# Attention maxima: two score banks become one buffer of 1024 columns with one VectorE reduction

## The edit

The two maxima banks become one buffer of 1024 columns across two banks. Both matmuls of a tile wait until the whole of the tile before has been read, and one semaphore increment follows the second. VectorE reads the 1024 columns in one reduction, which writes the negated maximum directly; the reduction that combined the two halves is gone. The transposed maxima still use the start of the same memory. The buffer count is as before: one tile's maxima are in PSUM at a time.

```diff
-        max_ps = [room.ps(f"max{n}", [P, 512]) for n in range(HALVES)]
+        max_ps = room.ps("max", [P, SEQ])
-        turned_ps = max_ps[0][:].bitcast(BF16)[:, 0:P]
+        turned_ps = max_ps[:, 0:512].bitcast(BF16)[:, 0:P]
...
                         if t == 0:
                             pe.wait_ge(q_in[head.slot], head.slot_at(16 * STACK_DMAS))
                             pe.wait_ge(k_in[head.slot], head.slot_at(16 * STACK_DMAS))
+                            pe.wait_ge(shift_ready, head.at(1, 0))
+                        pe.wait_ge(max_read, head.at(TILES, t))
                         for half in range(HALVES):
-                            if t == 0 and half == 0:
-                                pe.wait_ge(shift_ready, head.at(1, 0))
-
-                            pe.wait_ge(max_read, head.at(TILES * HALVES, max(0, t * HALVES + half - HALVES + 1)))
-                            pe.matmul(max_ps[half][:], q_stack[head.slot][0:STACK, t * P:(t + 1) * P],
-                                      k_stack[head.slot][0:STACK, half * 512:(half + 1) * 512],
-                                      start=True, stop=True).then_inc(max_full[half], 1)
+                            mm = pe.matmul(max_ps[:, half * 512:(half + 1) * 512],
+                                           q_stack[head.slot][0:STACK, t * P:(t + 1) * P],
+                                           k_stack[head.slot][0:STACK, half * 512:(half + 1) * 512],
+                                           start=True, stop=True)
+                        mm.then_inc(max_full, 1)
...
                     def read_max(head, t):
-                        for half in range(HALVES):
-                            vec.wait_ge(max_full[half], head.at(TILES, t + 1))
-                            vec.tensor_reduce(half_max[:, t, half:half + 1], max_ps[half][:], X_AXIS,
-                                              ALU.max).then_inc(max_read, 1)
+                        vec.wait_ge(max_full, head.at(TILES, t + 1))
+                        vec.tensor_reduce(q_max[:, t:t + 1], max_ps[:], X_AXIS, ALU.max,
+                                          negate=True).then_inc(max_read, 1)
 
                     def split_max():
-                        vec.wait_ge(max_read, maxima.at(TILES * HALVES, TILES * HALVES))
-                        vec.tensor_reduce(q_max[:], half_max[:], X_AXIS, ALU.max, negate=True).then_inc(vec_step, step.one())
+                        vec.wait_ge(max_read, maxima.at(TILES, TILES))
                         for part in range(SPLITS):
-                            step.wait()
+                            if part:
+                                step.wait()
```

More of the change, by code:

```diff
@@ L1633, in stage_attention @@
         prob = [sb(f"prob{n}", [P, TILES, SEQ]) for n in range(2)]
-        half_max, q_max = sb("half_max", [P, TILES, HALVES]), sb("q_max", [P, TILES])
+        q_max = sb("q_max", [P, TILES])
         max_cols = sb("max_cols", [P, P], BF16)
@@ L1649, in stage_attention @@
         q_in, k_in = [sem(f"q_in{n}") for n in range(SLOTS)], [sem(f"k_in{n}") for n in range(SLOTS)]
-        max_full = [sem(f"max_full{n}") for n in range(HALVES)]
-        max_read, max_split, max_turned, shift_ready = (
-            sem("max_read"), sem("max_split"), sem("max_turned"), sem("shift_ready"))
+        max_full, max_read, max_split, max_turned, shift_ready = (
+            sem("max_full"), sem("max_read"), sem("max_split"), sem("max_turned"), sem("shift_ready"))
         score_full, prob_ready = sem("score_full"), sem("prob_ready")
```

## The computation

```python
q = _lin(xn, Wq, bq).reshape(b, n, H, HD) / np.sqrt(HD)
k = _lin(xn, Wk, bk).reshape(b, n, H, HD)
score = jax.nn.softmax(jnp.einsum('bihd,bjhd->bhij', q, k), axis=-1)
v = _lin(xn, Wv, bv).reshape(b, n, R, HD)
out = jnp.einsum('bhij,bjrd->bihrd', score, v)
qv = _lin(xn, Wqv, bqv).reshape(b, n, H, 1, QK) / np.sqrt(QK)
qv = jnp.broadcast_to(qv, (b, n, H, R, QK))
comp = jnp.concatenate([qv, out], axis=-1) @ Ws.T + bs
comp = jax.nn.softmax(comp, axis=3)
out = (comp * out).sum(axis=3).reshape(b, n, DIM)
```

## Baseline

| | before |
|---|---|
| measured time, median of 3 runs | 3635.78 us (3634.4 to 3636.08) |
| profiled execution, span | 3635.0 us |
| PE (TensorE matmul) busy | 3205.5 us, 88% |
| DVE (VectorE) busy | 2314.9 us, 64% |
| ACT (ScalarE) busy | 1318.0 us, 36% |
| POOL (GpSimd) busy | 582.3 us, 16% |
| from 2200 to 2600 us, inside the attention: PE busy | 399.76 of 400.00 us |
| the same stretch: DVE busy | 257.80 us |
| the same stretch: granted TensorE clock | 1.00 |
| maxima matmuls (L1795), weight loads (PEld) waiting for the reduction L1897, 2020 to 3440 us | 22.0 us, 54 times, 0.4 at most |
| VectorE waiting for maxima matmuls L1795, whole span | 420.2 us, 380 times |

### Profiler output for the unedited kernel

One profiled execution on the slowest core, in us unless ns is written; L12 is line 12 of the kernel. 1 busy time (PEld: TensorE's weight loads), 2 busy tenths in 40 slices (PEclk: granted clock), 3 DMA queues, 4 the chain that ended last, 5 costly groups with the idle time before them and its releaser, 6 DMA issues. The chain is left out here.

```text
span 3635.0 us, 54594 instructions
## 1 busy us (share of the span) xinstructions
PE 3205.5 (88%) x18592; PEld 2606.8 (72%) x18592; DVE 2314.9 (64%) x4929; ACT 1318.0 (36%) x1827; POOL 582.3 (16%) x563
## 2 busy tenths in 40 slices
PE   4998957999999999955589999999999999995776
PEld 2777745777777777734458888888888888885665
DVE  4776556666556666558666666666666666636776
ACT  1444433232222222212334444444444444433443
POOL 0111120000000000014201221111111122223343
PEclk6999978999999999976689999999999999997888
DMA  3010021000000000023320000000000000001111
GB/s 111 18 35 18 24 96 48 18 7 18 13 18 7 13 18 6 12 69 107 124 79 18 17 17 17 17 18 19 19 18 17 17 17 17 18 1 61 49 49 38
DMA packets 103035, 118.60 MB, mean 33 GB/s; under 512 B 16948, under 2 KB 80116, under 8 KB 102396
## 3 DMA queue, kind: packets, MB, share of 16 engines
q1 hardware_dynamic: 102188, 116.57, 10.5%
q10 hardware_dynamic: 720, 0.40, 0.0%
HBM read 80.73 MB, written 31.98 MB: 31 GB/s over the span
## 5 line engine op out<-in xcount | busy, mean ns | idle before, releaser
L1830 PEld LDWEIGHTS at_out<-at_values,at_prob 128*128 128x128 f32 x8192 | 1035.6, 189 | 79.5 <-issue 2.3
L1830 PE MATMUL at_out<-at_values,at_prob 128*128 (+1 forms) x8192 | 1054.7, 280 | 0.0
L1897 DVE TENSOR_REDUCE at_half_max<-at_max 128x1 f32<-128x512 f32 x1024 | 658.6, 685 | 426.2 <-PE at_max L1795 420.2
L1872 ACT ACTIVATE at_prob<-at_score 128x1024 f32<-128x1024 f32 x512 | 524.3, 1024 | 746.3 <-PE at_score L1805 744.4
L1082 ACT ACTIVATE moe_hidden<-moe_hidden,moe_b 128x512 f32<-128x512 f32 x320 | 219.8, 689 | 718.5 <-PE moe_hidden L125 656.1
L1795 PE MATMUL at_max<-at_k_stack,at_q_stack 96*128 96x512 bf16 x1024 | 325.1, 387 | 24.0 <-DMA at_k_stack<-parts_dram 15.2
L1805 PE MATMUL at_score<-at_q_stack,at_k_stack 120*128 120x512 bf16 x1024 | 306.8, 380 | 0.4 <-ACT at_prob L1872 0.4
L1761 POOL TENSOR_TENSOR at_product<-at_mixed,at_weight 128x1024 f32<-128x1024 f32 x64 | 123.4, 1928 | 1141.8 <-DVE at_weight L1952 1141.8
L1204 DVE TENSOR_TENSOR moe_hidden<-moe_hidden,moe_spread 128x512 f32<-128x512 f32 x256 | 175.6, 686 | 202.8 <-ACT moe_hidden L1082 200.6
L123 PE MATMUL moe_hidden<-moe_x_t_hi,moe_w_hi 128*128 128x512 f32 x640 | 302.4, 472 | 0.0
L125 PE MATMUL moe_y<-moe_scaled_hi,moe_w_lo 128*128 128x512 f32 x640 | 254.9, 398 | 0.0
(11 more groups left out here) (365 smaller groups left out, 5059.9 us busy)
## 6 DMA issues: line engine op xcount, KB each, us to landing
parts_dram<-pj_parts SPq DMA_DIRECT2D x16, 768.0 KB, 3.5
at_q_stack<-parts_dram SPq DMA_DIRECT2D x384, 32.0 KB, 1.7
at_k_stack<-parts_dram SPq DMA_DIRECT2D x384, 32.0 KB, 1.7
moe_x<-x_ga_dram SPq DMA_DIRECT2D x16, 512.0 KB, 3.9
moe_load_staging<-in_moe_w_dram SPq DMA_DIRECT2D x16, 512.0 KB, 4.8
ga_x_ln<-in_x_dram SPq DMA_DIRECT2D x4, 1024.0 KB, 5.8
ga_x_res<-in_x_dram SPq DMA_DIRECT2D x4, 1024.0 KB, 5.7
x_ga_dram<-ga_x_res SPq DMA_DIRECT2D x8, 512.0 KB, 2.9
```

The lines of the kernel that those rows point to most:

```text
L1830: mm = pe.matmul(bank[:, place:place + V_USED], prob[head.half][:, j, t * P:(t + 1) * P], values[:, b * TILES + j, 0:V_USED], start=(j == ...
L1872: act.activation(prob[scoring.half][:, t], score_ps[t % 2][:], ACT.Exp).then_inc(prob_ready, 1)
L1897: vec.tensor_reduce(half_max[:, t, half:half + 1], max_ps[half][:], X_AXIS, ALU.max).then_inc(max_read, 1)
```

## Forecast, written ahead of the run

The prediction took TensorE to bound the attention stage. Hand-overs between heads add 37 us, the start about 12, and the removed reduction gains nothing: 3684 us forecast, range 3664 to 3698.

## Timing with the edit

| | before | after |
|---|---|---|
| measured, median | 3635.93 us (3634.4 to 3638.72) | 3684.01 us (3682.89 to 3695.7) |
| span of the profiled execution | 3635.0 us | 3681.6 us |
| DVE busy | 2314.9 us | 2284.0 us |
| PE busy | 3205.5 us | 3215.3 us |

What follows compares the result with a forecast made beforehand.

Steps and rivals of the forecast that it cites:

- The kernel is bound by TensorE, and VectorE matters only where tiles 0, 1 and 2 of the next head stand close together: Attention stage: TensorE almost without a gap; VectorE short only where three maxima tiles have just eight mix matmuls between them.
- The read of 1024 columns takes 1.22 us, from reads of 64 and 512: VectorE's wide maxima read: estimated 1.22 us against 1.29 for two reads, so little is won in length.
- 0.6 us a head, 37 us in all: Hand-over between heads: later reads and loads delay score and mix about 0.6 us in each of 62 heads, 37 us.
- Tile 1's delay: Hand-over between heads: tile 0's read ends at 2208.49, so tile 1's load moves 0.2 us to 2208.52.
- the way from a load to what follows it: Hand-over between heads: tile 1's load at 2208.52, its read from 2209.27 to 2210.49; score and mix about 0.6 us later.
- The start costs about 12 us in 14 tiles: First head and a half, nothing mixed: serial tiles take 2.0 us or more against 1.38; some 14 add about 12 us.
- The removed combining reduction is worth nothing: Behind a head's last maxima read: the 0.17 us saved by the removed reduction is eaten by that read ending later.
- The sum: Whole kernel: 37 us from the heads and about 12 from the start, giving 3684 us; slower 0.93.
- The way to the other side: Wide read about 0.85 us, tile 2's load ready as early as before, shorter chain: about 3632 us; faster 0.03.

## Looking back

### Why the prediction was right

The main cause of the outcome: the change serialises the matmuls of a tile (128 queries against 1024 keys, eight tiles to a head) with its read. Before, with two banks and a semaphore for each, VectorE read the first bank while the second matmul ran, and TensorE refilled the first bank while VectorE read the second. With one buffer, one increment and one read, both overlaps are gone. With that hand-over put on the old two banks and two reductions, the kernel took 3699.8 us against 3635.8 us, so the loss needs no wide instruction: the hand-over costs 64 us. The changed kernel took 3684.0, 16 us less. Its one read takes 1.23 us where two took 1.29, and in the profiled executions the 63 heads took 11.5 us less, 0.18 a head, of which 0.12 are two waits for a read that are each 0.06 shorter. Another 4.9 us lie in the stage behind the attention; what makes them was not tried.

- **The kernel is bound by TensorE, and VectorE matters only where tiles 0, 1 and 2 of the next head stand close together.** Right. In the changed kernel the maxima loads wait for the read at tiles 1 and 2 (0.15 and 0.59 us), while at the later tiles a whole mix lies between and they don't wait. With the score tile moved into that place, so that it runs while tile 1 is read, the head fell from 22.71 to 22.28 us and the kernel from 3684.0 to 3658.9 us.
- **The read of 1024 columns takes 1.22 us, from reads of 64 and 512.** Right: 1.224 us. The Trainium skill (VectorE: DVE Perf Modes, "The TRN2 errata") gives (N+151)/0.96 ns for an fp32 tensor_tensor, which makes an estimated 1224 ns for 1024 elements; by that rule, the trace agrees, for a reduction out of PSUM too. The saving is 0.06 us a tile, 31.9 us of VectorE's busy time over the 512 tiles. The 64 combining reductions of 0.17 us are gone as well, but the casts behind them took 45.2 us in place of 34.0, which eats that. This was saved on an engine that was idle a third of the span.
- **0.6 us a head, 37 us in all.** The mechanism is right and the size a little too large: 0.53 us in a head, 32.4 us over 63. Tile 1's delay was put at 0.2 us and measured 0.23. The term that was too large is the way from a load to what follows it: I took 0.75 us from tile 1's load to its read, which holds for a load that comes freely, but behind a wait the load and the first matmul start together and it was 0.64; tile 2's score matmuls came 0.45 us behind its load, where a free load has 0.54, for the same reason. Both halves of the hand-over count: with the matmuls waiting for both banks and nothing else changed, those heads took 12.8 us more; with the reads waiting for the second matmul and nothing else changed, 19.8; with both, on the old reads, 44.0, more than the sum.
- **The start costs about 12 us in 14 tiles.** The mechanism is right and the size too small: 15.2 us. There were 16 tiles at about 0.85 us on average (6.9 + 6.6 us) and 1.7 us behind them. A tile took 2.35 us where I had at least 2.0. At 2.0 against 1.38, 14 tiles make 8.7 us; the rest of my 12 was an allowance for the lower clock that I did not work out. The two matmuls, most of which the reads had hidden before, are now in the chain, and at a granted clock of 0.50 (1.2 GHz) they take 1.03 us in place of 0.59 at 1.00 (2.4 GHz). With the serial start the clock stays at 0.50 longer: from 1835 to 1855 us it was 0.70 before and 0.50 after, with PEld busy 6.62 us before and 3.16 after, and 0.50 too with the hand-over of the change on the old banks and reductions.
- **The removed combining reduction is worth nothing.** Right in sum, though not for the reason given alone (the later end of the last read). The first cast, which took the reduction's place, now starts 0.2 us earlier and then lasts 0.37 us in place of 0.17, because GpSimd is at work then (below). From the end of the last read to the end of the last cast it is 1.22 us in the changed kernel (2224.53 to 2225.75), and also 1.22 us with the same hand-over and the reduction still there (2227.15 to 2228.37). The load for the transpose waits 0.30 us for that cast, but TensorE's matmuls show no gap there.
- **The sum.** 37 + 12 = 49 us were forecast and 48 measured, because the two errors, 5 us too much in the heads and 3 us too little in the start, nearly cancel: that the sum is met to 1 us is luck. The way to the other side, a wide read of about 0.85 us, did not occur.

### What to carry to other kernels

Two buffers with a semaphore each are a pipeline; joining them into one instruction's operand saves one fixed cost and lengthens the round trip by the matmul and by the read that used to overlap. Before joining, find the place where uses of the buffer follow each other most closely: round trip against the other work between two uses, not the engine's mean load. Here the round trip of tile 1, load to the next tile's load, was 1.92 us, with 1.10 us of mix matmuls beside it. If the joined form is wanted for other reasons, put independent work into that gap: here one swapped pair of tiles gave back 25 of the 48 us. (The kernel before was not run with that swap, so how much of it the old form would gain too is open.)

### What the runs showed of the hardware

**A VectorE cast waits for a GpSimd operation on SBUF.** The cast of 128x8 from f32 to bfloat16 lasts 0.17 us, unless it starts inside GpSimd's last addition of the head and that has more than 0.2 us to go. Timelines of the kernel after, in the first head that has such an addition and in a steady head, then of the kernel before:

```profile
1906.30 0.17 DVE L1904 CAST at_max_cols<-at_q_max 128x8 bf16<-128x8 f32 x1
1906.31 0.47 POOL L1771 TENSOR_TENSOR attended<-at_product 128x128 f32 x1 [0.44 <-POOL at_product L1767]
1906.50 0.30 DVE L1910 TENSOR_TENSOR at_q_max<-at_q_max,at_max_cols 128x8 f32<-128x8 f32 x1
...
2224.45 0.45 POOL L1771 TENSOR_TENSOR attended<-at_product 128x128 f32 x1 [0.41 <-POOL at_product L1767]
2224.56 0.37 DVE L1904 CAST at_max_cols<-at_q_max 128x8 bf16<-128x8 f32 x1
```

```profile
2247.58 0.46 POOL L1772 TENSOR_TENSOR attended<-at_product 128x128 f32 x1 [0.42 <-POOL at_product L1768]
2247.61 0.17 DVE L1902 TENSOR_REDUCE at_q_max<-at_half_max 128x8 f32<-128x16 f32 x1
2247.82 0.25 DVE L1906 CAST at_max_cols<-at_q_max 128x8 bf16<-128x8 f32 x1
```

Whenever it started, the lengthened cast ended about 0.03 us behind the end of the GpSimd operation (2224.93 behind 2224.90, 2248.07 behind 2248.04); the 129 lengthened casts from 1900 to 3290 us in the traces of all six kernels ended 0.01 to 0.04 us behind it. The cast at 1906.30 started 0.01 us ahead of the addition and was not lengthened, but the subtraction at 1906.50, which reads two operands from SBUF, was (0.30 in place of 0.17). The reduction at 2247.61, inside the same GpSimd operation, lasted its usual 0.17, as did all 172 such reductions. The Trainium skill (SBUF — State Buffer, "SBUF: two separate sides") says that a VectorE operation in a two-port mode, or with two SBUF inputs while GpSimd reads SBUF, contends with a GpSimd operation for a shared port pair: the one that starts first holds it for its whole instruction and the other is blocked. The trace agrees for the cast and the subtraction. The Trainium skill (SBUF — State Buffer, "Who interferes with whom") adds that a cast can run in such a mode and that a reduction on trn2 never contends; the trace agrees for the reduction, and no run here shows the cast's mode. No run took the GpSimd operation away, so this is read from the traces only. It means that removing a VectorE instruction of 0.17 us in front of such a cast can move the cast into the GpSimd operation and give nothing back.
